# A perceiver block on one core: moved contexts, a split rope, an earlier product for the last keys, and another order of matmuls in self-attention

## The chip, the cores and the metric

One core of a Trainium2 chip runs the whole block in one launch. The metric is device time in microseconds, as the median of the runs; a profiled execution shows where that time lies. TensorE (PE) multiplies into PSUM, VectorE (DVE), ScalarE (ACT) and GpSimd (POOL) work on SBUF (the first two on PSUM also), SyncE (SP) issues all transfers. Engines run their own instruction streams in program order and wait for each other through semaphores.

## The reference

64 batches of 32 tokens with 256 features, and 64 contexts of 257 rows with 64 features. Three residual blocks follow each other, each behind a layer norm:

```python
x = x + xattn(layernorm(x), ctx, Wq, w_kc_q, w_kc_kv, W_qr, W_kr, Wo)   # 16 heads, rope, 257 keys
x = x + attn(layernorm(x), q_w, kr_w, down_w, upk_w, upv_w, o_w)        # 32 heads, 8 groups, causal, 32 keys
x = x + (silu(layernorm(x) @ w_gate.T) * (layernorm(x) @ w_up.T)) @ w_down.T
```

Cross attention is, per batch and head: query = rope((x Wq) w_kc_q) W_qr, scores against rope(ctx) W_kr, softmax over 257 keys, context = weights times rope(ctx), then w_kc_kv and Wo. Everything is float32.

## The kernel before

The 2048 tokens are 16 tiles (NT) of 128. Four stages follow each other.

**Folds.** For each of 8 pairs of heads (p, lines 1083 to 1114) TensorE multiplies weights together (A = Wq times w_kc_q, SM = W_qr times W_kr, W2 = w_kc_kv times Wo), and between these it does the layer norm transposes of the first tiles and, from p = 2 on, the queries of tile 0 (`pre_units`): a unit is an even and an odd step of `step` with `has_q` alone.

**Cross attention** (`x_tiles`, `step(t, p, ...)`, 8 steps p per tile t). Step p does scores for item p of tile t (a batch and half of the heads), transposes the weights of step p - 1 and multiplies the values of step p - 2, and beside them computes a piece of the queries of tile t + 2: in even steps six products of 128x256 into `QB(0)` (column block c = 0), in odd steps twelve (c = 1, 2) into `QB(1)`, each block of float32 split in high and low parts (`product`, lines 953 to 960). In TensorE's order a step is: scores (L989), products (L957 to L959), in step 2 also the output projection of the tile before (L1016) with the part of the last key (L1020), transposes of weights (L1027), a transpose that spreads the reciprocals (L1035), values (L1047), and in even steps the query group (L1073).
VectorE in a step: the context of the step before (L1380, PSUM product times reciprocals), the maximum of the scores (L1385), a piece of the layer norm of tile t - 1 for the next stage (`norm`), the rope's three products (L1399, L1400, L1404) over all columns of the step, reciprocals (L1355), more norm. GpSimd adds the rope's products (L616), ScalarE makes the exponentials (L788) and empties PSUM. The norm has 11 parts of which three run per step from p = 3 on; the last (L1298) writes the normalised rows, TensorE transposes them in step 7 (L970).
The 257th key doesn't fit the 128-wide chunks. In tile 0, odd steps, TensorE forms `LK` = last keys times W2 for two pairs of heads (L1056), ScalarE copies it to `gs`, SyncE stores it to `last_keys` in DRAM (`save_last`) and loads it back tile by tile (`load_last`, L524), the first time after the loads for item 9.

**Self-attention** (`s_step(u, r, ...)`, 8 tiles u of 256 tokens, 8 steps r each). A step has queries and keys of one half group (30 or 24 products into `QS`), then scores of two steps before (L1174, sixteen matmuls 64 columns wide), transposes of weights of three steps before (L1181), values of four steps before (L1192, again 64 wide, against a block diagonal `bd` that ScalarE fills in L892), and at times values' and output projections. Softmax runs over VectorE (L1502, L1508, L1524, L1528), GpSimd (L709, L716) and ScalarE (L899); the rope over VectorE (L1496, L1511, L1516) and GpSimd (L701, keys in L699), then ScalarE masks the keys (L876, L880).

**Feed forward** (`f_step`), which the change doesn't touch.

PSUM has eight banks of 512 columns; the order of all groups is written out by hand, and a group waits before it writes a bank that another engine still reads.

## Time and profile before

| | us |
|---|---|
| median of three runs | 1140.52 (1139.74 to 1141.77) |
| the profiled execution | 1140.06 |
| its span, first to last instruction | 1138.3 |
| folds, until the first scores | 82.1 |
| sixteen tiles of cross attention | 82 to about 619 |
| self-attention | about 619 to 987 |
| feed forward | the rest |

The trace gives each instruction's start and length. Ends of matmuls are modelled and overlap the next start, so the distance from one start to the next is what a group takes. A row "L1174 ... x16" merges sixteen records. "[1.27 <-ACT words L799]" behind a row is the engine's idle time before it, and what ended it. VectorE was busy 828.0 us, GpSimd 635.4, ScalarE 567.5.

### The profile page before, as it was taken

Reading aid. Unit: us, or ns where it says so; the run is one execution under the profiler, and the core shown is the slowest. Engines: PE = TensorE matmul, PEld = TensorE weight load, DVE = VectorE, ACT = ScalarE, POOL = GpSimd, SP = SyncE. Lnnn points to the kernel's source line nnn. Section 1 sums busy time; section 2 is a strip of 40 time slices with the busy share of each in tenths; the row PEclk is TensorE's granted clock in tenths of the full one; section 3 lists DMA queues with packets and bytes.
Section 4 is the critical chain, followed back from the end, with each engine's and each line's share of the span. In section 5 each row is a group of like instructions: output and inputs, shape, how many; then the busy total and the mean of one; then the engine's idle time right before and its main releaser. Section 6 shows DMA issues by size and latency. Waiting matters only on the chain. (4 is left out here: it accounts for less than half of the span.)

```text
span 1138.3 us, 26320 instructions
## 1 busy us (share of the span) xinstructions
PE 1095.7 (96%) x9129; PEld 879.6 (77%) x9129; DVE 828.0 (73%) x1969; ACT 567.5 (50%) x1606; POOL 635.4 (56%) x985
## 2 busy tenths in 40 slices
PE   6989899999999999999988899999999999999998
PEld 5867577777777777777656688888888888799998
DVE  5767477777777777767764988787787789666674
ACT  3435344544454454444543676676666767622221
POOL 0257477666667766666774755555545546522221
PEclk8999899999999999999988999999999999999999
DMA  8303121211212121121421100000000000000000
GB/s 327 135 29 92 50 59 43 59 46 45 59 46 59 43 59 45 45 59 45 133 72 73 78 1 1 1 1 1 1 2 2 1 2 1 2 11 10 18 18 20
DMA packets 28511, 51.16 MB, mean 45 GB/s; under 512 B 3432, under 2 KB 17384, under 8 KB 26728
## 3 DMA queue, kind: packets, MB, share of 16 engines
q1 hardware_dynamic: 28392, 49.61, 13.9%
q8 instruction: 70, 1.15, 0.4%
q14 instruction: 49, 0.40, 0.1%
HBM read 46.45 MB, written 3.15 MB: 44 GB/s over the span
## 5 line engine op out<-in xcount | busy, mean ns | idle before, releaser
L957 PE MATMUL ps<-rounded 128*128 128x256 f32 (+1 forms) x1376 | 414.2, 301 | 3.0 <-ACT words L916 1.6
L959 PE MATMUL ps<-rounded 128*128 128x256 f32 (+1 forms) x1376 | 391.5, 285 | 0.0
L958 PE MATMUL ps<-rounded 128*128 128x256 f32 (+1 forms) x1376 | 391.4, 284 | 0.0
L957 PEld LDWEIGHTS ps<-rounded 128*128 128x128 f32 x1376 | 260.1, 189 | 71.1 <-issue 67.6
L959 PEld LDWEIGHTS ps<-rounded 128*128 128x128 f32 x1376 | 261.1, 190 | 1.4
L958 PEld LDWEIGHTS ps<-rounded 128*128 128x128 f32 x1376 | 260.9, 190 | 1.3
L616 POOL TENSOR_TENSOR words<-words 128x256 f32<-128x256 f32 (+1 forms) x128 | 128.6, 1005 | 171.9 <-DVE words L1404 171.0
L788 ACT ACTIVATE words<-ps,words 128x257 f32<-128x257 f32 x256 | 119.4, 472 | 175.0 <-DVE words L1385 169.6
L892 ACT COPY words<-ps 32x256 f32<-32x256 f32 x256 | 93.0, 363 | 53.3 <-PE ps L1181 51.0
L794 ACT COPY words<-ps 128x512 f32<-128x512 f32 x128 | 74.9, 585 | 68.6 <-PE ps L1027 67.1
L1399 DVE TENSOR_TENSOR words<-ps,words 128x256 f32<-128x256 f32 (+1 forms) x128 | 70.9, 554 | 49.9 <-PE ps L959 49.9
L1385 DVE TENSOR_REDUCE words<-ps 128x2 f32<-128x514 f32 x128 | 87.6, 685 | 23.8 <-PE ps L989 23.6
L701 POOL TENSOR_TENSOR words<-words 128x512 f32<-128x512 f32 x64 | 82.4, 1289 | 24.3 <-DVE words L1516 24.2
L750 POOL CAST rounded<-words 128x256 fp32r<-128x256 f32 x64 | 31.6, 494 | 113.8 <-DVE words L1588 113.8
L989 PE MATMUL ps<-words 64*128 64x257 f32 x512 | 91.3, 434 | 0.0
L1047 PE MATMUL ps<-words 128*64 128x128 f32 x1024 | 88.2, 289 | 0.0
L1027 PE MATMUL ps<-words 128*128 128x128 f32 x512 | 79.8, 279 | 6.3 <-ACT words L794 4.8
L709 POOL TENSOR_TENSOR words<-words 128x256 f32<-128x256 f32 x64 | 39.5, 617 | 79.9 <-DVE words L1508 78.2
L1496 DVE TENSOR_TENSOR words<-ps,words 128x768 f32<-128x768 f32 x64 | 52.5, 821 | 40.1 <-PE ps L959 40.0
L578 POOL TENSOR_TENSOR words<-words 128x514 f32<-128x514 f32 x64 | 76.0, 1187 | 0.0
L945 ACT ACTIVATE words<-ps 128x256 f32<-128x256 f32 x64 | 24.7, 386 | 101.7 <-PE ps L959 101.6
L1400 DVE TENSOR_TENSOR words<-ps,words 64x256 f32<-64x256 f32 (+1 forms) x128 | 71.6, 559 | 1.7
(125 smaller groups left out, 2017.2 us busy)
## 6 DMA issues: line engine op xcount, KB each, us to landing
words<-in_kvT SPq DMA_DIRECT2D x64, 257.0 KB, 2.6
words<-in_pairs SPq DMA_DIRECT2D x8, 1024.0 KB, 6.3
words<-in_kvn SPq DMA_DIRECT2D x64, 128.0 KB, 2.3
words<-in_x SPq DMA_DIRECT2D x2, 1024.0 KB, 9.7
words<-in_qS SPq DMA_DIRECT2D x1, 2048.0 KB, 8.2
words<-in_gu SPq DMA_DIRECT2D x2, 1024.0 KB, 9.2
words<-in_oS SPq DMA_DIRECT2D x1, 2048.0 KB, 7.8
out<-words SPq DMA_DIRECT2D x8, 256.0 KB, 2.1
```

Of the source, the lines that this page charges most:

```text
L578: nc.gpsimd.tensor_tensor(kraw[:, i], kraw[:, i], KCOS, ALU.mult).then_inc(kv_mul, 1)
L616: nc.gpsimd.tensor_tensor(m1[:, u, cols], m1[:, u, cols], m2[:, cols], ALU.add).then_inc(rope_added, 1)
L701: nc.gpsimd.tensor_tensor(rq[:, w % 2, g].rearrange("p (t c s) -> p c t s", c=2, s=32), a1, a2, ALU.add).then_inc(srope_added, 1)
L788: nc.scalar.activation(at[:, i, e], SC(t, p)[:, e], ACT.Exp, bias=nmax[:, i, e:e + 1], accum_out=rsum[:, i, e:e + 1]).then_inc(exp_done, 1)
L892: last = nc.scalar.copy(dst, TRS[32 * b:32 * b + 32].rearrange("p (k c s) -> p k c s", k=4, c=2))
L957: nc.tensor.matmul(o, wh, xh, start=first and j == 0, stop=False)
L958: nc.tensor.matmul(o, wh, xl, start=False, stop=False)
L959: ins = nc.tensor.matmul(o, wl, xh, start=False, stop=last and j == n - 1)
L989: last = nc.tensor.matmul(SC(t, p)[:, e], xq[rows, tp // 2, half, 4 * (tp % 2) + b], KT[rows, b], start=True, stop=True)
L1027: last = nc.tensor.transpose(TR[:, e, c * P:(c + 1) * P], at[:, 1 - i, e, c * P:(c + 1) * P], ident)
L1047: last = nc.tensor.matmul(CX[64 * e:64 * e + 64, :], kvn[:, slot, c], aT[:, i, e, c * P:(c + 1) * P], start=c == 0, stop=c == LC - 1)
L1385: nc.vector.reduce_max(nmax[:, i], SC(t, p), AX.X, negate=True).then_inc(mx_ready, 1)
```

## The change

- **Contexts in odd steps.** VectorE's context product leaves the front of even steps: an odd step n takes the context of step n - 1 at its front as before, and its own right behind the rope (in tiles without queries behind the reciprocals).
- **Odd projection roped in two parts.** The three query blocks have places of their own: c = 0 and 1 are the two halves of bank 0, c = 2 is half of bank 1. TensorE signals block 1 by itself (`qb_first`); VectorE ropes it with three products of 256 columns, signals `rope_first`, and ropes block 2 with three more. As bank 0 is shared, an odd product waits for the even rope of the same pair of steps (`rope_mul`, n + 16 for n + 15), and an even one for block 1 of the odd rope.
- **Norm over two tiles.** Two parts a step from p = 3 on; in step 0 of the next tile VectorE makes a bias from mean and reciprocal deviation, ScalarE the normalised rows (Identity with scale and bias), and TensorE transposes them in step 1. The last tile keeps three parts a step and ends in step 7.
- **Last keys at the beginning.** Loads, rope and transpose of the last keys come with the first folds (p = 1), `LK` is formed in odd steps 3 and 7 of the units among the folds, `gs` has four parts, and three of the four saves stand ahead of SyncE's first loads of keys, the fourth at m = 5. `klT` lies where `klraw` was, cleared by GpSimd.
- **Self-attention: transposes first.** In TensorE's step the transposes of weights stand ahead of the scores, which are followed by the values.

Declarations of semaphores and of places, and blocks that only move, are cut:

```diff
@@ -235,8 +236,8 @@
-def QB(i):
-    return ps[:, 1, :] if i else ps[:, 0, 0:FT]
+def QB(c):
+    return ps[:, c // 2, c % 2 * FT:c % 2 * FT + FT]
...
@@ -474,6 +478,8 @@
     sp.dma_start(xres[:, NT // 2:], xt[:, NT // 2:]).then_inc(ld_x[1], 16)
+    sp.dma_start(klraw[0:64], a["kvn"][:, 0, LC]).then_inc(ld_l, 16)
+    sp.dma_start(klcos[0:64], a["ncos"][0:1, LC].to_broadcast([64, P])).then_inc(ld_l, 16)
     sp.dma_start(XCOS, a["xcos"]).then_inc(ld_tab, 16)
...
@@ -527,8 +532,8 @@
     for m in range(4, 60):
-        if m in (6, 7, 8, 9):
-            save_last(m - 6)
+        if m == 5:
+            save_last(3)
         load_keys(m, m % 2)
@@ -658,15 +663,17 @@
-    split_x_lo(0, 0)
-    pre_units(step, 0, XP - 1)
     pool.wait_ge(ld_l, 32)
...
     last.then_inc(kl_ready, 1)
+    pool.wait_ge(kl_ready, 1)
+    nc.gpsimd.memset(klT, 0.0).then_inc(klT_zero, 1)
+    split_x_lo(0, 0)
+    pre_units(step, 0, XP - 1)
     pool.wait_ge(fold_done, 4 * (XP - 1))
@@ -797,14 +804,19 @@
             nc.scalar.copy(rsp[:, i], RB).then_inc(rb_evac, 1)
-        if is_tile(t, 0) and i:
-            act.wait_ge(g_done, p // 2 + 1)
-            if p > 4:
-                act.wait_ge(g_saved[p // 2 % 2], 16)
-            nc.scalar.copy(gs[:, p // 2 % 2], LK).then_inc(g_evac, 1)
-        if p == 7 and has_a and has_prev:
-            lnT_out(t + NT, t - 1, 6)
+        if isinstance(t, int) and t < 0 and p % 4 == 3:
+            k = 2 * t + 4 + p // 4
+            act.wait_ge(g_done, k + 1)
+            nc.scalar.copy(gs[:, k], LK).then_inc(g_evac, 1)
+        if has_a and isinstance(t, int) and (is_tile(t, NT - 1) and p == 7 or p == 0 and t > 1):
+            k = t - 1 if p else t - 2
+            act.wait_ge(lnT_done, NT + k)
+            wait_alone(act, ln_bias, k + 1, act_tick)
+            nc.scalar.activation(hn[:, 0], xres[:, k], ACT.Identity, bias=nbias, scale=rstd[:, 0]).then_inc(hn_ready, 1)
+        if has_a and (is_tile(t, NT - 1) and p == 7 or p == 1 and t > 1):
+            lnT_out(t + NT if p == 7 else t + NT - 1, t - 1 if p == 7 else t - 2, 6)
         if has_a and tp % 2 and p == 3 and not is_tile(t, NT - 1) and not is_tile(t, NT - 3):
...
@@ -992,7 +1005,10 @@
             j = 4 * (tp % 2) + p // 2
-            at_least(pe, rope_mul, n + 15)
+            if i:
+                pe.wait_ge(rope_mul, n + 16)
+            else:
+                at_least(pe, rope_first, 4 * t + p // 2 + 8)
             if isinstance(t, int) and t < 0:
@@ -1004,13 +1020,17 @@
                 cols = slice(c * P, (c + 1) * P)
-                last = product(QB(i)[:, (c - i) * FT:(c - i + 1) * FT],
+                last = product(QB(c),
                                [(A[0][:, kc, j, cols], A[1][:, kc, j, cols]) for kc in range(KD)],
                                [(x[:, 0, kc], x[:, 1, kc]) for kc in range(KD)])
+                if c == 1:
+                    last.then_inc(qb_first, 1)
             last.then_inc(qb_done, 1)
...
             pe.wait_ge(cx_evac, 8 * t)
+            if t > 1:
+                pe.wait_ge(lnT_evac, t + NT - 1)
             pe.wait_ge(q_ready, 4 * t + 8 if not isinstance(t, int) else min(64, 4 * t + 8))
@@ -1048,22 +1068,19 @@
             last.then_inc(av_done, 1)
-        if is_tile(t, 0) and i:
-            pe.wait_ge(q_ready, p // 2 + 8)
-            if p == 1:
-                pe.wait_ge(klT_evac, 1)
-            nc.tensor.matmul(LK, klT, W2[:, p - 1:p + 1].rearrange("p r d -> p (r d)"), start=True,
+        if isinstance(t, int) and t < 0 and p % 4 == 3:
+            j = 4 * (t + 2) + p // 2
+            pe.wait_ge(q_ready, j)
+            nc.tensor.matmul(LK, klT, W2[:, j - 1:j + 1].rearrange("p r d -> p (r d)"), start=True,
                              stop=True).then_inc(g_done, 1)
-        if p == 7 and has_a and has_prev:
-            pe.wait_ge(q_ready, 4 * t + 11 if not isinstance(t, int) else min(64, 4 * t + 11))
-            ln_transposes(t + NT, 0, 6)
+        if has_a and (is_tile(t, NT - 1) and p == 7 or p == 1 and t > 1):
+            pe.wait_ge(q_ready, min(64, 4 * t + p // 2 + 8))
+            ln_transposes(t + NT if p == 7 else t + NT - 1, 0, 6)
         if i == 0 and (has_q or is_tile(t, NT - 2) and p == 0) and not (is_tile(t, -2) and p == 0):
-            if p == 0 and has_prev:
-                pe.wait_ge(lnT_evac, t + NT - 1)
-            if is_tile(t, 0) and p or is_tile(t, 1) and p == 0:
-                pe.wait_ge(g_evac, (8 * t + p) // 2)
+            if isinstance(t, int) and (t < 0 or t == 0 and p == 0) and p % 4 == 0:
+                pe.wait_ge(g_evac, 2 * t + 4 + p // 4)
             j = (4 * (tp % 2) + p // 2 + 7) % 8
@@ -1110,6 +1127,11 @@
             first_rows(2 * p - 1)
+        if p == 1:
+            pe.wait_ge(kl_ready, 1)
+            nc.tensor.transpose(LKT, kl[0:64], ident[0:64, 0:64]).then_inc(klT_done, 1)
+        if p == 2:
+            pe.wait_ge(klT_evac, 1)
         if p > 1:
...
@@ -1160,6 +1180,13 @@
             last.then_inc(sqk_done, 1)
+        if alive(r, 3, cur, prev):
+            pe.wait_ge(sweights_ready, n - 2)
+            at_least(pe, bd_act, n - 3)
+            for e in range(2):
+                last = nc.tensor.transpose(TRS[:, e * P:(e + 1) * P], sm[:, 1 - g, e * P:(e + 1) * P], ident)
+            last.then_inc(strans_done, 1)
         if alive(r, 2, cur, prev):
...
@@ -1354,31 +1374,46 @@
-        def norm(slot):
-            part = 3 * (p - 3) + slot
-            if has_prev and has_a and 3 <= p <= 6 and slot < 3 and part <= LN_STEPS:
-                if part == 0:
-                    wait_alone(dve, op_evac, t, dve_tick)
-                ln_part(part, t - 1, t - 1)
-        if (p >= 3 and has_a) or (p < 3 and has_prev):
-            dve.wait_ge(av_done, n - 2)
-            if p == 3:
+        def context(m, t, p, tp, i):
+            dve.wait_ge(av_done, m - 1)
+            if p == 2:
                 at_least(dve, op_done, t)
-            b, half = x_item((p + 5) % 8)
+            b, half = x_item((p + 6) % 8)
             dst = ctxT[:, 4 * half:4 * half + 4, 32 * b:32 * b + 32]
-            dve.wait_ge(rb_evac, n - 2)
-            if p == 2:
+            dve.wait_ge(rb_evac, m - 1)
+            nc.vector.tensor_tensor(dst, CX.rearrange("p (g s) -> p g s", g=4),
+                                    rsp[:, i].rearrange("p (g s) -> p g s", g=4), ALU.mult).then_inc(cx_evac, 1)
+            if p == 1:
...
                                         ALU.mult).then_inc(ae_ready, 1)
-            nc.vector.tensor_tensor(dst, CX.rearrange("p (g s) -> p g s", g=4),
-                                    rsp[:, 1 - i].rearrange("p (g s) -> p g s", g=4), ALU.mult).then_inc(cx_evac, 1)
+        def norm(slot):
+            last = is_tile(t, NT - 1)
+            if has_prev and has_a and p >= 3:
+                part, k = (3 * (p - 3) + slot, t - 1) if last else (2 * (p - 3) + slot, t - 1)
+                if slot < (3 if last else 2) and part < LN_STEPS:
+                    if part == 0:
+                        wait_alone(dve, op_evac, t, dve_tick)
+                    if part == 3 and k:
+                        dve.wait_ge(hn_ready, NT + k)
+                    ln_part(part, k, k)
+            if has_a and slot == 0 and (last and p == 7 or p == 0 and t > 1):
+                k = t - 1 if p else t - 2
+                wait_alone(dve, ln_step, LN_STEPS * (k + 1), dve_tick)
+                nc.vector.tensor_scalar(nbias, mv[:, 0, 0:1], rstd[:, 0], -1.0, ALU.mult,
+                                        ALU.mult).then_inc(ln_bias, 1)
+        if i and ((p >= 3 and has_a) or (p < 3 and has_prev)):
+            context(n - 1, t, p - 1, tp, 0)
         if has_a:
@@ -1386,25 +1421,38 @@
-            dve.wait_ge(qb_done, n + 17)
             at_least(dve, rope_added, n + 15)
...
                 at_least(dve, qt_done, 4 * t + p // 2 + 7)
-            cols, cs, m = (slice(FT, CH * FT), slice(1, CH), CH - 1) if i else (slice(0, FT), slice(0, 1), 1)
-            q, r1v, r2v = (v.rearrange("p (c b s) -> p c b s", c=m, b=2 * BT)
-                           for v in (QB(i), m1[:, u, cols], m2[:, cols]))
-            cos = XCOS[:, cs].unsqueeze(2).to_broadcast([P, m, 2 * BT, 32])
-            sin = XSIN[:, cs].unsqueeze(2).to_broadcast([P, m, 2 * BT, 32])
-            nc.vector.tensor_tensor(r1v, q, cos, ALU.mult)
-            nc.vector.tensor_tensor(r2v[0:64], q[64:128], sin[0:64], ALU.mult)
-        if p == 0 and has_a:
+            for c in (1, 2) if i else (0,):
+                if c == 1:
+                    dve.wait_ge(qb_first, 4 * t + p // 2 + 9)
+                else:
+                    dve.wait_ge(qb_done, n + 17)
+                cols = slice(c * FT, (c + 1) * FT)
+                q, r1v, r2v = (v.rearrange("p (b s) -> p b s", b=2 * BT)
+                               for v in (QB(c), m1[:, u, cols], m2[:, cols]))
+                cos = XCOS[:, c].unsqueeze(1).to_broadcast([P, 2 * BT, 32])
+                sin = XSIN[:, c].unsqueeze(1).to_broadcast([P, 2 * BT, 32])
+                nc.vector.tensor_tensor(r1v, q, cos, ALU.mult)
+                nc.vector.tensor_tensor(r2v[0:64], q[64:128], sin[0:64], ALU.mult)
+                if p == 0 and has_a:
+                    reciprocals()
+                last = nc.vector.tensor_tensor(r2v[64:128], q[0:64], sin[64:128], ALU.mult)
+                if c == 1:
+                    last.then_inc(rope_first, 1)
+            last.then_inc(rope_mul, 1)
+        elif p == 0 and has_a:
             reciprocals()
-        if has_q:
-            nc.vector.tensor_tensor(r2v[64:128], q[0:64], sin[64:128], ALU.mult).then_inc(rope_mul, 1)
+        odd_values = i and ((p >= 2 and has_a) or (p < 2 and has_prev))
+        if odd_values and has_q:
+            context(n, t, p, tp, 1)
         norm(1)
...
             reciprocals()
+        if odd_values and not has_q:
+            context(n, t, p, tp, 1)
         if p == 2 and (is_tile(t, NT - 2) or is_tile(t, NT - 1)):
...
```

## Rows read from the trace of the kernel before

**Rows 1.** The page, its first part: busy time, share and instructions of each engine.

```profile
PE 1095.7 (96%) x9129; PEld 879.6 (77%) x9129; DVE 828.0 (73%) x1969; ACT 567.5 (50%) x1606; POOL 635.4 (56%) x985
```

**Rows 2.** Windows: busy us (instructions) of each engine, granted clock, DMA share, GB/s.

```profile
60.00:82.00 22.00, 18.10 (x115) 12.58 (x113) 13.54 (x28) 6.41 (x20) 11.78 (x14) 1.00 0.04 13
...
115.00:148.00 33.00, 28.66 (x204) 20.70 (x202) 17.67 (x48) 11.54 (x37) 16.41 (x31) 0.90 0.18 53
...
346.00:379.00 33.00, 32.73 (x261) 24.34 (x260) 24.69 (x62) 15.74 (x53) 23.80 (x43) 1.00 0.18 51
```

**Rows 3.** Timeline, one step of self-attention: start, length, engine, line, tiles, shapes.

```profile
799.79 0.28 PE L958 MATMUL ps<-rounded 128*128 128x256 f32 x1
...
799.90 0.28 PE L959 MATMUL ps<-rounded 128*128 128x256 f32 x1
...
800.11 0.69 PE L1174 MATMUL ps<-words 128*64 128x64 f32 x16
...
800.73 0.44 PE L1181 MATMUL ps<-words 128*128 128x128 f32 x2
...
801.10 1.08 PE L1192 MATMUL ps<-words 128*64 128x256 f32 x8
```

**Rows 4.** Timeline, self-attention: the work behind the weights of two steps.

```profile
795.09 0.69 PE L1174 MATMUL ps<-words 128*64 128x64 f32 x16
...
804.14 1.49 ACT L892 COPY words<-ps 32x256 f32<-32x256 f32 x4
...
804.65 0.62 POOL L716 TENSOR_TENSOR words<-words 128x256 f32<-128x256 f32 x1
...
805.86 0.69 PE L1174 MATMUL ps<-words 128*64 128x64 f32 x16
```

**Rows 5.** Timeline, cross attention in its steady part: an odd and an even step.

```profile
302.83 0.60 PE L1027 MATMUL ps<-words 128*128 128x128 f32 x4
...
303.26 0.27 PE L1035 MATMUL ps<-words 128*128 128x128 f32 x1
...
304.44 0.68 DVE L1404 TENSOR_TENSOR words<-ps,words 64x512 f32<-64x512 f32 x1
...
305.52 0.60 PE L1027 MATMUL ps<-words 128*128 128x128 f32 x4
305.59 0.29 DVE L1380 TENSOR_TENSOR words<-ps,words 128x128 f32<-128x128 f32 x1
...
306.03 0.30 PE L1035 MATMUL ps<-words 128*128 128x128 f32 x1
...
307.38 0.42 DVE L1404 TENSOR_TENSOR words<-ps,words 64x256 f32<-64x256 f32 x1
...
308.35 0.39 PE L957 MATMUL ps<-rounded 128*128 128x256 f32 x1
```

**Rows 6.** Timeline, folds: VectorE's even rope, and TensorE's odd product after it.

```profile
63.68 0.42 DVE L1404 TENSOR_TENSOR words<-ps,words 64x256 f32<-64x256 f32 x1
...
63.71 0.39 PE L957 MATMUL ps<-rounded 128*128 128x256 f32 x1
```

**Rows 7.** Timeline, tile 0: TensorE's product for the last keys and the next scores.

```profile
87.37 1.02 PE L1056 MATMUL ps<-words 128*128 128x512 f32 x2
88.33 0.70 PE L989 MATMUL ps<-words 64*128 64x257 f32 x4
```

**Rows 8.** Timeline, tile 1: the load of the last keys and its reader.

```profile
126.74 1.15 SPq L524 DMA_DIRECT2D words<-last_keys  x2
...
128.99 1.19 PE L1020 MATMUL ps<-words 64*128 64x256 f32 x2 [4.31 <-DMA words<-last_keys]
```

**Rows 9.** Groups by line: count, busy us, mean ns, idle us before them and releaser.

```profile
L788 ACT ACTIVATE words<-ps,words 128x257 f32<-128x257 f32 x256 | 119.4, 472 | 175.0 <-DVE words L1385 169.6 <-POOL words L629 5.4
...
L876 ACT ACTIVATE words<-words 128x256 f32<-128x256 f32 x64 | 32.7, 511 | 52.7 <-POOL words L699 52.3
...
L945 ACT ACT_TABLE_LOAD x1 | 1.3, 1283 | 0.0
```

51 lines of the change are left out of this document (23 added, 28 removed).

## Prediction

> **What bounds the kernel now.** The page comes first: TensorE is busy 1095.7 us, 96% of the span [rows 1]. So only two things shorten this kernel: idle stretches of TensorE, and time inside its busy share that isn't streaming. The table of windows says where idle time is left: a tile of cross attention shows almost none (32.73 of 33), the stretch 60:82 ahead of tile 0 lacks 3.9 us, and 115:148 lacks 4.3 and ran at a mean clock of 0.90 [rows 2]. The rest has to be read in the timeline, from the start of one group of matmuls to the start of the next, because the modelled ends overlap and hide waits. The profiled execution took 1140.06 us against a median of 1140.52; I sum changes against the former and state the forecast for the median, 0.4 us higher.
>
> **Self-attention, transposes ahead of the scores.** In one step the last two products start at 799.79 and 799.90, the scores (L1174, 64 columns wide) at 800.11, the transposes (L1181, 128 wide) at 800.73, the weighted values (L1192, 64 wide) at 801.10, then the next product [rows 3]. Products follow each other at 0.12 us, so the scores at 800.11 start 0.09 us late; four transposes that stay in one shape take 302.83 to 303.26, 0.107 each [rows 5], so the two here should take 0.21 and take 0.37. Each change between 128 and 64 columns thus costs some 0.15 us (0.09 to 0.10 before the first matmul, 0.05 to 0.06 in it). The old order changes four times a step: product to scores, to transposes, to values, to product. The new one changes twice: product and transposes are both 128 wide, scores and values both 64. That is 2 x 0.15 = 0.30 us a step; the lower bound is the 0.16 seen around the transposes alone. The Trainium skill (TensorEngine Tiling (Array Packing), Key Properties) says that changing the tiling mode, and not merely the tile, drains TensorE; by that rule too two drains a step go, and the surplus in the rows agrees with it.
>
> Does TensorE get to use it? The new first group needs two things: weights from GpSimd (L716) and a TRS buffer that ScalarE (L892) has emptied. In the odd step L892 ends at 804.14 + 1.49 = 805.63, against the even product's end at 805.86: 0.23 of cover; L716 ends at 805.27, 0.59 of cover [rows 4]. That chain starts two steps earlier, with the even product whose scores started at 795.09 [rows 4], over VectorE, GpSimd (L699) and ScalarE (L876 to L904): 10.54 us. TensorE would come for it after 10.77 - 2 x 0.30 - 0.09 (the transposes start 0.09 earlier than the scores did) = 10.08. It stalls some 0.5 us. The stall lengthens the next pair, which then just fits; the other two pairs of the eight steps hold a value projection and have a microsecond more. So an eight-step tile gains 8 x 0.30 - 0.5 - 0.1 = 1.8 us. Six full tiles: 10.8; the first (bound by VectorE's weight splitting) and the last (ScalarE prepares gate weights) 1.2 together. **-12 us**, bounds -5 (0.16 a step, less the stalls) and -18 (0.30 in nearly every step).
>
> **Cross attention, steady tiles.** In even steps TensorE waits between transposes and the broadcast transpose (L1027 to L1035): 0.51 us at 305.52 against 0.43 at 302.83, because L1035 needs the context product L1380 (305.59 + 0.29 = 305.88), which VectorE takes up only after the rope (L1404, 304.44 + 0.68), a piece of norm and the reciprocal [rows 5]. Between 145 and 545 us this gap is 0.49 or more in 36 of 48 even steps (three of a tile's four, the row's 0.51 among them, up to 0.87), 4.3 us in all over 12 tiles; before every second output projection another 0.27 on the same product, and 0.03 after each late L1035. That is 0.55 us a tile. The change runs the context right behind the rope in the odd step, and starts the rope after 6 of 12 products instead of 12. Six operations of 0.42 (L1404's short form [rows 5]) replace three of 0.69: 0.45 us more work, 0.6 earlier start, so the context ends about 0.5 us earlier than now: the gap closes. Taking L1298 off VectorE and adding a small bias operation cancels against those 0.45. **New wait:** since QB(0) and QB(1) now share bank 0, TensorE's odd products wait for the whole even rope. In steady tiles the rope ends at 307.38 + 0.42 = 307.80 and the product starts at 308.35 [rows 5]: 0.55 of cover, kept since the even step's maximum isn't behind a context any more. 13.5 tiles x 0.55: **-7.5 us**, bounds -3 and -9. Behind this new wait on TensorE's queue stands everything of the odd step; all of VectorE's chain waits for that.
>
> **The same wait before tile 0.** In the units interleaved with the folds no scores stand between even and odd product. There the even rope ends at 63.68 + 0.42 = 64.10, but the product starts at 63.71 [rows 6]: the new wait costs 0.45 with its latency. Five units repeat that; the first has not even a query group between, and waits for a whole rope, three operations of 0.42 and 0.3 of latency: 1.6; the other two nearly nothing. +3.9, all on the path, since TensorE runs from unit to unit without a stall there. Of the 3.9 us that 60:82 lacks [rows 2], part is TensorE waiting for the sums of odd ropes; ropes in two parts and a moved matmul in between take an estimated 0.5 off. **+3.4.**
>
> **Last keys.** Four L1056 leave tile 0: from 87.37 to the next group 0.96, in the three other steps 1.06 [rows 7]: -4.1. They come back in the folds, 0.85 to 0.9 each behind 128-wide products: +3.5, less 0.1 for the transpose of the keys, which moves to where TensorE waits for first statistics. Their copies, saves and two early loads are hidden (SyncE's loads of the first keys are now queued behind the third save and so behind the sixth unit; GpSimd asks for them only after the seventh. Were they late, TensorE would wait at tile 0's first scores). **-0.7.** The stall behind them does not go: TensorE sits 4.31 us before L1020 for the transfer issued at 126.74 [rows 8], and that issue is still queued behind the key load for item 9, which GpSimd releases in the same step. The granted clock then fell (0.90 mean in [rows 2]); I leave both as they are, with 3 us either way for where the low clock falls.
>
> **Norm.** Ten parts spread 2 a step instead of 3, and ScalarE forms the normalised rows (Identity with scale and bias; the nearest row is L876, 0.51 us) where it waits for the next maximum: 175.0 us of idle ahead of 128 steps' exponentials, 1.4 a step [rows 9]. No load of function tables comes with it: L876, a scaled copy, alternates with exponentials, and the program has one load at its start and the one for L945 [rows 9]. The Trainium skill (ScalarE: Activation LUTs, Table sets) puts identity into every set as filler, so by it there is none either. Transposes move from step 7 to step 1: same cost. **0.**
>
> **Sum:** -12 - 7.5 + 3.4 - 0.7 = -16.8: 1140.06 - 16.8 = 1123.3, for the median **1123.7 us**. All terms at their good ends give 1112, at their poor ends 1138; they will not coincide, so the likeliest case alone spans 1116 to 1131.
>
> **Rivals.**
> 1. *The drain isn't what is saved.* If the surplus around L1174 and L1181 belongs to these groups and not to the changes, or ScalarE's chain binds every pair, self-attention gains 3 to 4 us, not 12: 1132. For: cover of 0.23 us. Against: it has 1.1 in two pairs of four. 12%.
> 2. *The stall at 124.6 us goes too.* If GpSimd reaches the key sum earlier, up to 4.3 us and about 3 of low clock vanish: 1117. Against: GpSimd has a backlog in that step. 8%.
> 3. *Slower: the new bank wait binds in the steady tiles.* TensorE's odd product waits for the even rope. If VectorE, whose odd step now has 0.45 us more, reaches the even rope more than 0.55 us later than today, each of 55 pairs pays the rest; at 0.9 us later it is 55 x 0.35 = 19 us, with the 7.5 lost: 1150. It decides from 0.72 us on, where 55 x 0.17 eats the other 9.3. Against: the context moved away from the even step's front and norm parts thinned out. 6%.
> 4. *A table load per norm.* Two loads of 1.28 us and the operation of 0.51, less 1.4 of idle [rows 9]: 14 tiles x 1.7 = 24 us: 1148. 3%.
> My forecast 71%.
>
> **How the numbers follow.** The range 1115 to 1133 holds the forecast's own span and rivals 1 and 2 in part or whole. A measurement here tells about 0.2% (2.3 us). Faster: forecast, 1 and 2 without their tails, 0.88. Slower: 3 and 4, 0.09. Same: the tails, 0.03.
>
> **What would show it.** L1181 starts 0.12 us after the last product and L1174 to L1192 takes about 0.52; product to product falls from 5.74 to about 5.45, except for one stall of 0.5 on L892 in eight steps. In the steady tiles L1027 to L1035 is 0.43 in every step and a tile takes about 32.6 us for 33.2. Tile 0 starts near 89 us for 82.1 and each odd fold product waits for L1404's successor. L1020 still waits 4 us for last_keys. Wrong would be: TensorE waiting for VectorE before odd products in the steady tiles, table loads in ScalarE's list, or 64-wide groups that cost as much without a change of shape.

## The result, and the profile after

The changed kernel took 1131.72 us (median of ten timed executions, 1130.14 to 1136.84) against 1140.45 us for the kernel before (1138.64 to 1141.77): ratio 0.9934, 95% interval [0.9919, 0.9949]. That is faster by 8.7 us in the medians and by some 7.5 us by the ratio, where 16.8 were forecast. The profiled execution took 1134.2 us with a span of 1132.4.

Line numbers from here on are those of the changed kernel, or of the run that a section is about, where the kernel before isn't named. The first part of the changed kernel's page, to be read beside [rows 1]:

```profile
PE 1076.8 (95%) x9129; PEld 876.0 (77%) x9129; DVE 846.6 (75%) x2160; ACT 575.9 (51%) x1621; POOL 635.2 (56%) x986
```

and its table of windows, beside [rows 2]:

```profile
60.00:82.00 22.00, 19.67 (x144) 15.16 (x142) 14.03 (x34) 8.54 (x26) 6.02 (x6) 1.00 0.18 55
115.00:148.00 33.00, 28.66 (x222) 21.55 (x222) 20.18 (x54) 13.66 (x45) 19.15 (x35) 0.95 0.15 42
346.00:379.00 33.00, 33.00 (x271) 24.89 (x270) 26.26 (x76) 17.01 (x55) 24.32 (x43) 1.00 0.20 52
```

TensorE's busy time fell by 19 us, yet the span by only 5.9: idle time came in. A steady tile has none left (33.00 of 33), so the new idle time is elsewhere. Where it is shows when the span is cut at the first scores, at the starts of the output projections (L1036) and of self-attention's weighted values (L1212):

| stretch, us | before | after | change | forecast |
|---|---|---|---|---|
| to tile 0's first scores | 82.14 | 93.90 | +11.8 | +6.9 |
| to the first output projection | 38.82 | 35.21 | -3.6 | -4.1 |
| to the second | 40.55 | 38.44 | -2.1 | in the next |
| twelve tiles more | 396.70 | 387.84 | -8.9 | -7.5 |
| to the first weighted values | 76.32 | 76.84 | +0.5 | 0 |
| first to last weighted values | 357.36 | 353.65 | -3.7 | -12 |
| rest | 146.39 | 146.53 | +0.1 | 0 |

The sum is -5.9 in this pair of executions. The ten executions of the changed kernel order by granted clock: 1130.1 to 1130.4 us at a mean of 0.991 (four), 1130.9 at 0.987, 1132.6 to 1134.4 at 0.985 (three), 1136.7 and 1136.8 at 0.980; the profiled one had 0.985, that of the kernel before 0.987. Two rows of the forecast are off: the stage before tile 0, and self-attention.

**Self-attention.** The timeline of the changed kernel: a stalled step (transposes at 791.61), the way from it to the next one (802.38), and a step without a stall; [rows 3, 4] show the old order:

```profile
791.61 0.41 PE L1188 MATMUL ps<-words 128*128 128x128 f32 x2 [0.30 <-ACT words L905]
...
792.68 0.42 DVE L1549 SCALAR_TENSOR_TENSOR words<-ps,words 128x256 f32<-128x256 f32 x1 [0.37 <-PE ps L1201]
...
796.47 0.73 POOL L706 TENSOR_TENSOR words<-words 128x256 f32<-128x256 f32 x1 [0.36 <-DVE words L1563]
...
797.24 0.51 ACT L889 ACTIVATE words<-words 128x256 f32<-128x256 f32 x1 [1.39 <-POOL words L706]
...
799.96 0.42 ACT L912 ACTIVATE words<-words 128x256 f32<-128x256 f32 x1
...
800.75 1.49 ACT L905 COPY words<-ps 32x256 f32<-32x256 f32 x4
...
802.38 0.41 PE L1188 MATMUL ps<-words 128*128 128x128 f32 x2 [0.28 <-ACT words L905]
...
813.86 0.28 PE L972 MATMUL ps<-rounded 128*128 128x256 f32 x1
813.98 0.38 PE L1188 MATMUL ps<-words 128*128 128x128 f32 x2
814.29 0.69 PE L1201 MATMUL ps<-words 128*64 128x64 f32 x16
814.81 1.03 PE L1212 MATMUL ps<-words 128*64 128x256 f32 x8
```

At 813.98 the transposes start 0.12 us after a product: no switch to pay there, as forecast, and from the scores (814.29) to the weighted values it is 0.52 us. At 802.38 they wait for ScalarE, which has yet to empty the buffer that they write (L905, until 800.75 + 1.49 = 802.24). The view of waits from 660 to 980 us (six tiles and most of the last) counts this:

```profile
PE ps L1188 <- ACT words L905: 5.9, 13, 2.4
PE ps L1188 <- POOL words L723: 1.8, 3, 0.7
```

Twelve of the thirteen are of 0.3 us, two in each tile; the one of 2.4 us is in the last tile:

```profile
971.80 0.41 PE L1188 MATMUL ps<-words 128*128 128x128 f32 x2 [2.43 <-ACT words L905]
```

**Before tile 0.** The timeline of the first unit, and the view of waits from 20 to 100 us:

```profile
31.15 0.42 DVE L1442 TENSOR_TENSOR words<-ps,words 64x256 f32<-64x256 f32 x1
...
31.62 0.58 PE L970 MATMUL ps<-rounded 128*128 128x256 f32 x1 [1.39 <-DVE words L1442]
```

```profile
PE ps L970 <- DVE words L1442: 4.9, 8, 1.4
PE ps L1090 <- POOL words L621: 1.7, 1, 1.7
```

The first line is the bank wait of [rows 6], once in each of eight units. Other waits of this stretch got shorter. In the kernel before, the same view has

```profile
PE ps L1073 <- POOL words L616: 3.1, 2, 2.8
PE ps L970 <- DVE words L1432: 1.9, 1, 1.9
```

where the changed kernel has 1.7 (L1090, the query group) and 1.6 (the layer norm transposes): 1.7 us less, so that 3.2 us are new. In the same stretch the granted clock stayed low for longer. Windows 15:40 of the kernel before, then of the changed one (columns as in [rows 2]; the granted clock stands third from the end):

```profile
15.00:40.00 25.00, 21.44 (x142) 18.27 (x142) 19.95 (x61) 9.29 (x22) 4.15 (x5) 0.80 0.69 265
```

```profile
15.00:40.00 25.00, 20.02 (x107) 16.05 (x107) 17.95 (x60) 8.15 (x20) 4.54 (x7) 0.66 0.61 235
```

A mean of 0.80 is 25 x 0.20 / 0.5 = 10 us at half clock (1.2 GHz), 0.66 is 17 us. In 60:90 the changed kernel has 0.94, another 3.4 us, and the one before 1.00.

**Steady tiles and last keys.** From the transposes of weights to the transpose that spreads the reciprocals (the broadcast transpose) it now takes 0.43 us in even steps too, against 0.51 [rows 5], except in the step behind each output projection, where it is 0.49 as before; the wait of 4 us behind the first output projection stays, as forecast [rows 8]:

```profile
319.85 0.60 PE L1047 MATMUL ps<-words 128*128 128x128 f32 x4
320.28 0.27 PE L1055 MATMUL ps<-words 128*128 128x128 f32 x1
...
137.07 0.93 PE L1040 MATMUL ps<-words 64*128 64x256 f32 x2 [4.34 <-DMA words<-last_keys]
```

### The profile page after: what moved, and what is told of

Its sections match the earlier page's. It is cut to its first block, busy times and chain, and to the rows that moved or that the text cites. A ratio compares the mean times of both kernels' runs of the same rounds, so it can differ in the third digit from the quotient of the medians.

```text
span 1132.4 us, 26523 instructions
## 1 busy us (share of the span) xinstructions
PE 1076.8 (95%) x9129; PEld 876.0 (77%) x9129; DVE 846.6 (75%) x2160; ACT 575.9 (51%) x1621; POOL 635.2 (56%) x986
## 3 DMA queue, kind: packets, MB, share of 16 engines
q8 instruction: 70, 1.15, 0.4%
## 4 chain that ended last, share of the span: by engine, by line
PE 74%; DVE 9%; ACT 8%; issue 4%; POOL 4%; DMA 1%; DVEq 0%; ACTq 0%; SPq 0%; POOLq 0%
PE ps L970 14%; PE ps L972 11%; PE ps L971 11%; PE ps L1002 6%; PE ps L1067 6%; PE ps L1036 5%; PE ps L1047 5%; PE ps L1090 4%; PE ps L1201 3%; PE ps L1212 2%; ACT words L905 2%; ACT words L893 2%; DVE words L1563 2%; ACT words L889 1%; PE ps L1188 1%
## 5 line engine op out<-in xcount | busy, mean ns | idle before, releaser
L905 ACT COPY words<-ps 32x256 f32<-32x256 f32 x256 | 93.0, 363 | 28.9 <-PE ps L1188 26.7
L1438 DVE TENSOR_TENSOR words<-ps,words 128x256 f32<-128x256 f32 x192 | 81.1, 423 | 26.3 <-PE ps L972 21.1
L1439 DVE TENSOR_TENSOR words<-ps,words 64x256 f32<-64x256 f32 x192 | 81.7, 426 | 2.6
L1442 DVE TENSOR_TENSOR words<-ps,words 64x256 f32<-64x256 f32 x192 | 80.2, 418 | 2.8
```

Source lines behind the costliest of these rows:

```text
L905: last = nc.scalar.copy(dst, TRS[32 * b:32 * b + 32].rearrange("p (k c s) -> p k c s", k=4, c=2))
L1439: nc.vector.tensor_tensor(r2v[0:64], q[64:128], sin[0:64], ALU.mult)
```

## The experiments

Ratios are against the kernel before, measured beside each group of runs; the changed kernel itself stands at 0.9934. Places are from the profiled execution of each.

**1. Self-attention, scores first again** (`s_scores_first`).

```diff
-                if alive(r, 3, cur, prev):
-                    ...
                 if alive(r, 2, cur, prev):
                     ...
+                if alive(r, 3, cur, prev):
+                    ...
```

> The changed kernel with one part undone: in self-attention each step again computes the scores before the transposes; all else as changed. Theory A (what the trace of the changed kernel shows): the new order saves 0.29 us in each step, but in the even steps 0 and 2 of a tile the transposes now wait 0.45 us for the softmax, so the saving is -1.15 us per tile of eight steps; undone, the time rises by 3 to 4.5 us, to about 1135.5 us (0.9957 of the kernel before), and the two stalls are gone. Theory B (the forecast): the order is worth 12 us, so 1143 to 1144 us. Theory C (the order is worth nothing, and the -3.7 us of the stage come from elsewhere): 1131.7 us, ratio 0.993.

1136.38 us, 0.9973 [0.9956, 0.9989]: 4.4 us more than the changed kernel. A tile of eight steps takes 45.85 us again, against 44.70, and the view of waits over 660 to 980 us, which had thirteen waits for L905, has one. Theory A. The new order is worth some 4 us, not 12 (first to last weighted values 357.3 us against 353.65; a stretch of low clock in the first tile of the changed kernel's execution hides another 1.2): the forecast's largest term was three times too big.

**2. The mixed order** (`s_mixed`).

```diff
-                if alive(r, 3, cur, prev):
+                if alive(r, 3, cur, prev) and not (prev and r in (0, 2)):
                     ...
                 if alive(r, 2, cur, prev):
                     ...
+                if alive(r, 3, cur, prev) and prev and r in (0, 2):
+                    ...
```

> The changed kernel, but in self-attention's steps 0 and 2 of a tile (from the second tile on) the scores stand before the transposes again; in the six other steps the transposes stay first. Theory A: the stall of 0.45 us exists because in these two steps the transposes are reached before the softmax that they need, and everything behind them (the scores, and through them the next softmax) is late by it; with the scores first there no step stalls, each of the pairs (0,1) and (2,3) takes 0.29 us less than the 10.76 us that it takes now (saved in its odd step), so 0.5 to 0.6 us per tile, 4 to 5 us in all: about 1127.5 us, ratio 0.9886. Theory B (a closed loop of transposes, ScalarE, scores, VectorE and back sets 10.76 us for such a pair, whatever the order within it): no gain or a loss of up to 1 us against the changed kernel, 1131.7 to 1133 us, and a stall shows up at the transposes of the odd step instead.

1129.61 us, 0.9901 [0.9874, 0.9928], an interval that overlaps that of the changed kernel; the tile takes 44.20 us, 0.50 less than with transposes first throughout, and this is the firmer figure. Its waits over 660 to 980 us (L1188 and L1208 are the two places of the transposes):

```profile
PE ps L1188 <- POOL words L723: 0.9, 2, 0.5
...
PE ps L1208 <- ACT words L905: 0.5, 2, 0.3
```

and a step 0 or 2 in its timeline, where scores come 0.21 us after the last product and transposes 0.62 us later:

```profile
801.18 0.28 PE L972 MATMUL ps<-rounded 128*128 128x256 f32 x1
801.39 0.69 PE L1201 MATMUL ps<-words 128*64 128x64 f32 x16
802.01 0.44 PE L1208 MATMUL ps<-words 128*128 128x128 f32 x2
802.37 1.08 PE L1219 MATMUL ps<-words 128*64 128x256 f32 x8
```

So two steps that pay the two switches (2 x 0.29) run the tile faster than two steps that stall. Theory B, a loop that sets 10.76 us for a pair whatever its order, is out: such a pair now takes 10.5. The gain is at the lower end of what theory A gave (0.5 to 0.6 us a tile), and the time 2 us above its figure.

**3. The last keys loaded earlier** (`last_keys_earlier`).

```diff
-                if m == 9:
+                if m == 7:
                     load_last(0)
                     load_last(1)
```

> The changed kernel, but the two first loads of the last keys' products from DRAM (tiles 0 and 1) stand in SyncE's queue two key blocks earlier (they are issued at about 121 us instead of 134.7 us). The last matmul of the first output projection waits 4.34 us for such a load in the changed kernel, as in the one before, and the clock falls to half for 3.4 us behind it. Theory A: the wait goes and the low clock with it, 4.3 us and some 1.0 to 1.7 us of the half-speed stretch: 1125.5 to 1127.5 us, ratio 0.987 to 0.989. Theory B: what follows (the evacuation of the projection, the transposes' wait) is bound by VectorE's or GpSimd's chain anyway, and only 1 to 2 us of it are got: 1130 us, ratio 0.991.

1126.94 us, 0.9878 [0.985, 0.9905]. The two loads are issued at 120.82 us, L1040 waits for no transfer any more, and first to second output projection takes 32.49 us, the length of any other tile, instead of 38.44: 5.95 us, of which 4.3 are the wait; the other 1.6 fit the 3.4 us at half clock behind it, which are gone too. Theory A. This wait stood in [rows 8] of the kernel before, and it alone is worth 0.0056 of the time, where the whole change brought 0.0066.

**4. The odd projection's parts in the opposite order** (`odd_second_first`).

```diff
-                    for c in (1, 2) if i else (0,):
+                    for c in (2, 1) if i else (0,):
+                        if c == 1:
+                            pe.wait_ge(rope_mul, n + 16)
```

with the same order in VectorE's rope, and an even projection waits for the whole odd rope.

> The changed kernel, but the two parts of an odd step's projection are computed, and roped, in the opposite order: first the column block that has bank 1 to itself, then the one that shares bank 0 with the even projection; an even projection then waits for the whole rope of the odd one before it. Theory A: the wait of the first odd product for the even rope (the same bank) in the weight folds, 4.9 us over eight waits with the longest of 1.4 us at half clock, is covered by the other product (0.7 us at full clock), which takes 3 to 5 us off the stage before the first tile (first scores at 89 to 91 us, not 93.9), with the steady tiles unchanged at 32.5 us: 1127 to 1129 us, ratio 0.988 to 0.990. Theory B: the wait comes back at the even product behind the odd rope in the steady tiles (0.1 to 0.5 us per pair of steps, 48 pairs or more), which costs 5 to 20 us: 1135 to 1150 us.

1141.93 us, 1.0024 [1.001, 1.0038]. Both theories hold, each in its stage: first scores at 86.02 us instead of 93.90, and tiles of 33.53 us instead of 32.48, where the view of waits over 170 to 560 us now has

```profile
PE ps L970 <- DVE words L1441: 9.9, 35, 0.3
```

1.05 us in each of a dozen tiles and more outweighs the 7.9. Turning the order round moves the wait: before tile 0 the six bank waits of 0.4 to 0.5 us are gone and the first is halved (1.39 to 0.69 us), and a wait of the next even product for the odd rope comes in the tiles.

**5. The odd rope whole again** (`odd_rope_whole`): bank 1 for both of its column blocks, no wait for the even rope.

```diff
-            return ps[:, c // 2, c % 2 * FT:c % 2 * FT + FT]
+            return ps[:, 1, (c - 1) * FT:c * FT] if c else ps[:, 0, 0:FT]
...
-                    if i:
-                        pe.wait_ge(rope_mul, n + 16)
-                    else:
-                        at_least(pe, rope_first, 4 * t + p // 2 + 8)
+                    at_least(pe, rope_mul, n + 15)
```

> The changed kernel with one part undone: the odd projection is roped in one part again (three operations of 0.69 us, started after both products), and has bank 1 to itself, so no product waits for the even rope; contexts in odd steps, norm and last keys as changed. Theory A (bank wait and its stretch of low clock cost 7.9 us ahead of tile 0; the parts bring little in the tiles, since three operations of 0.69 end about when six of 0.42 do that start 0.6 us earlier): first scores near 86 us, tiles 32.5 to 32.7 us, 1124 to 1127 us, ratio 0.988. Theory B (the parts are what closes the gap in the tiles): tiles of 33 us or more, 1131 us or more.

1128.0 us, 0.9908 [0.9876, 0.994]. First scores at 83.95 us, tiles of 32.49 to 32.55 us. Theory A in the places, while the time is above its 1124 to 1127. By the ratios it gives 0.0026, 3 us, and the two intervals overlap; the profiled execution had little low clock (0.93 in 15:40), which probably not all have. The rope in two parts is thus worth 0.04 us a tile, and the bank wait that it brings costs more than that before tile 0.

**6. A context in every step again** (`contexts_each_step`).

```diff
-                if i and ((p >= 3 and has_a) or (p < 3 and has_prev)):
-                    context(n - 1, t, p - 1, tp, 0)
+                if (p >= 3 and has_a) or (p < 3 and has_prev):
+                    context(n - 1, t, p - 1, tp, 1 - i)
...
-                if odd_values and has_q:
-                    context(n, t, p, tp, 1)
```

> The changed kernel with one part undone: VectorE multiplies each context at the beginning of the step behind its values, one in every step, and no longer two in the odd steps; the odd rope stays in two parts, the norm as changed. Theory A (the forecast: the context behind a whole odd rope is what TensorE waits for in even steps): the gaps ahead of the broadcast transpose come back, and since an odd step of VectorE holds 0.45 us more rope than in the kernel before, they are no smaller than there: 33.1 to 33.6 us per steady tile, 8 to 16 us in all, 1140 to 1148 us. Theory B (the rope in two parts alone closes the gap): 32.5 us per tile and 1131.7 us.

1133.47 us, 0.9941 [0.9925, 0.9957], tiles of 32.48 us to the hundredth. Theory A, the forecast's, is out: the part that it credited with closing the gap can be undone for nothing. That the rope in two parts does it instead, as theory B says, isn't shown by this run alone; run 7 tells.

**7. Both undone** (`whole_and_contexts_each`): edits 5 and 6 together.

> The changed kernel with two parts undone at once: the odd rope in one part (bank 1 to itself), and a context in every step; what stays of the change in the steady tiles is the norm over two tiles and its rows formed by ScalarE. Undone alone, each of the two parts left the tile at 32.5 us. Theory A (either of the two is enough to close the gap ahead of the broadcast transpose, and with neither it is back): tiles of 33.0 to 33.3 us, 5.5 to 9 us in all, so 1133 to 1137 us, ratio 0.994 to 0.997. Theory B (it is the norm, whose pieces and 0.4 us operation stood ahead of the contexts on VectorE, that closes the gap): tiles of 32.5 us, 1128 us, ratio 0.990, as with the whole odd rope alone.

1126.74 us, 0.9901 [0.9878, 0.9923], tiles of 32.49 to 32.55 us. Theory B: the norm alone is enough to close the gap. VectorE's timeline shows how. First the kernel before, between its odd rope and the context of [rows 5]:

```profile
305.15 0.18 DVE L1280 BATCH_NORM_AGGREGATE words<-words 128x2 f32<-128x6 f32 x1
305.25 0.13 DVE L1355 RECIPROCAL words<-words 128x2 f32<-128x2 f32 x1
305.48 0.15 DVE L1282 TENSOR_SCALAR words<-words 128x1 f32<-128x1 f32 x1
```

then this kernel, from its odd rope to its context, and TensorE's broadcast transpose:

```profile
306.45 0.68 DVE L1434 TENSOR_TENSOR words<-ps,words 64x512 f32<-64x512 f32 x1
...
307.17 0.21 DVE L1307 TENSOR_SCALAR words<-words 128x1 f32<-128x1 f32 x1
...
307.30 0.15 DVE L1370 RECIPROCAL words<-words 128x2 f32<-128x2 f32 x1
...
307.37 0.27 DVE L1380 TENSOR_TENSOR words<-ps,words 128x128 f32<-128x128 f32 x1
...
307.90 0.27 PE L1050 MATMUL ps<-words 128*128 128x128 f32 x1
```

With three pieces of norm a step two of them lie between the rope (ends 305.12) and the context (starts 305.59, 0.47 later); with two a step it is one, and 0.24 us (307.13 to 307.37). The context ends at 307.64, 0.26 us before TensorE needs it; in the kernel before it ended at 305.88, and the broadcast transpose came at 306.03, where 305.52 + 0.43 = 305.95 was to be had.

**8. The norm undone** (`norm_undone`): three pieces a step in steps 3 to 6 and rows formed by VectorE again, contexts in odd steps and the rope in parts kept.

```diff
-                        part, k = (3 * (p - 3) + slot, t - 1) if last else (2 * (p - 3) + slot, t - 1)
-                        if slot < (3 if last else 2) and part < LN_STEPS:
+                    part = 3 * (p - 3) + slot
+                    if has_prev and has_a and 3 <= p <= 6 and slot < 3 and part <= LN_STEPS:
```

> The changed kernel with one part undone: the norm stands within one tile again, three pieces a step in steps 3 to 6 with its rows formed by VectorE, and its transposes in step 7. Contexts in the odd steps and the rope in two parts stay. With both of these undone and the norm as changed, a steady tile still took 32.5 us. Theory A (the norm alone closes the gap; contexts and rope in parts contribute nothing): the gap is back, 33.0 to 33.3 us a tile, 1138 to 1142 us, ratio 0.999 to 1.002. Theory B (the norm is enough, and so are the two other parts together, as the forecast had it): 32.5 to 32.6 us a tile, 1132 to 1133 us, ratio 0.993 to 0.994. Between them (each pays a share): 32.7 to 32.9 us.

1136.9 us, 0.9972 [0.9952, 0.9992], tiles of 32.55 and 32.80 us in turn, 32.68 on average: between the theories. The gap ahead of the broadcast transpose is closed here too (0.43 us), so contexts and rope in parts do close it, as forecast; what remains is 0.2 us a tile at other groups (query groups, the values ahead of one of them, the norm's transposes). Over twelve tiles that is 2.4 us; by the ratio this run is 4.3 us above the changed kernel, and the rest stays open.

**9. The norm's rows by VectorE** (`norm_rows_by_vectore`): run 7 with

```diff
-                        nc.vector.tensor_scalar(nbias, mv[:, 0, 0:1], rstd[:, 0], -1.0, ALU.mult,
-                                                ALU.mult).then_inc(ln_bias, 1)
+                        ln_part(LN_STEPS, k, k)
```

and without ScalarE's operation.

> The changed kernel with whole odd rope and a context in every step (32.5 us a tile, 0.9901), in which the normalised rows of a tile are formed by VectorE again (one operation of 0.42 us in step 0, in place of the bias operation there), not by ScalarE; the norm's ten other pieces stay at two a step. Theory A (it is the pieces at two a step, out of step 6 and away from the contexts, that count): tiles stay at 32.5 us, ratio 0.989 to 0.991. Theory B (it is the 0.42 us operation that VectorE lost): one step of eight gets late by up to 0.4 us, 32.7 to 32.9 us a tile, 3 to 6 us in all, ratio 0.993 to 0.996.

1127.82 us, 0.9888 [0.9861, 0.9915], tiles of 32.50 to 32.58 us: theory A. It is the thinner spread of the pieces, not the operation that VectorE lost (its place is step 0 here, not step 6, so spread and place were not told apart).

**10. The last keys in tile 0 again** (`last_keys_in_tile0`): products and copies back in its odd steps, the saves among the loads of tile 0.

> The changed kernel with one part undone: the four products of the last keys, their copies and their four saves are in tile 0's odd steps again, not in the units before it. Theory A (the forecast's terms): the stage before tile 0 gets 3.5 to 4 us shorter (first scores near 90 us), tile 0 3.6 to 4.1 us longer, first to second output projection stays 38.4 us: 1131 to 1132.5 us. Theory B (four matmuls of 512 columns and full precision in the units add to the low clock there): 1129 us, first scores below 89 us.

1134.92 us, 0.9954 [0.994, 0.9968]. First scores 3.6 us earlier (90.33), first output projection at the same 129.06, as theory A has it; the next 2 us come from the stretch behind it (40.42 us for 38.44), where the mean granted clock in 130:150 was 0.83 against 0.91. Run 1, whose code is the changed kernel's up to there, has the same 0.83 and 40.31 us, so this isn't due to the last keys. Moving them is no gain by itself; the median lies above the range of either theory, probably by low clock.

**11. The first unit swapped** (`first_unit_swapped`): edit 4 for the first unit ahead of tile 0 alone.

> The changed kernel, but in the first unit ahead of tile 0 alone the odd projection's two parts are computed and roped in the opposite order, so that its bank wait of 1.39 us (at 30.2 us, inside a stretch of low clock) is covered by the product of the other part. Theory A (that wait within the stretch is what keeps the clock low until 35 us, where it was high again at 29.4 us in the kernel before): the wait shrinks by 0.7 to 1.0 us, the first stretch of low clock ends by 29 us (10.2 us or less, not 17.1), and first scores start at 89 to 90.5 us, 3.4 to 4.9 us earlier. Theory B (the clock goes by something else): only the wait's 0.7 to 1.4 us are saved, the stretch still lasts 13.7 to 17.1 us, first scores at 92.5 to 93.2 us.

1131.79 us, 0.9939 [0.9921, 0.9958], first scores at 89.95 us. Its windows 15:40:

```profile
15.00:40.00 25.00, 21.05 (x120) 16.99 (x121) 19.14 (x62) 8.53 (x21) 5.27 (x8) 0.73 0.70 271
```

0.73 is 13.5 us at half clock, what theory B allowed; run 2, with the wait left in, has the same 0.73. The first scores are where theory A had them, because 60:90 ran at full clock this time. The median didn't move. Whether the first wait holds the clock down stays open.

**12. Two combinations.** `together` takes edits 2, 3 and, ahead of tile 0 only, 4; `best` takes edits 2, 3 and 5.

> The changed kernel with three edits at once: the mixed order of self-attention (scores first in steps 0 and 2), the two early loads of the last keys' products, and the opposite order of the odd projection's two parts, now in the units before tile 0 alone (from tile 0 on the order is the changed kernel's). If the three act on separate stretches, their gains add: first scores near 86 us (-7.9), first to second output projection 32.5 us (-6), self-attention's tile 44.2 us (-0.5), steady tiles 32.5 us as they are: 1131.7 - 7.9 - 6 - 3.7 = 1114 us, ratio 0.977. Rival: the loads of the first keys (issued at 86 to 99 us in the changed kernel) are late for a tile 0 that starts 8 us earlier, which gives 2 to 4 us back at its scores: 1117 us, ratio 0.980.

> The changed kernel with three edits: the odd projection roped in one part with bank 1 to itself (no wait of a product for the even rope), the mixed order of self-attention, the early loads of the last keys' products. Measured alone against the kernel before they stand at 0.9908, 0.9901 and 0.9878, the changed kernel at 0.9934; if the gains add, 0.9934 - 0.0026 - 0.0033 - 0.0056 = 0.982, about 1119.5 us. By the places in the traces (first scores at 84 to 87 us, first to second output projection 32.5 us, self-attention's tile 44.2 us) it would be 1131.7 - 5 - 6.3 - 3.7 = 1116.7 us, 0.979. Rival: the stretches of low clock move to other places and give back 3 us: 0.982 to 0.984, no better than the version with the opposite order in the units ahead of tile 0 (0.9818).

`together`: 1120.12 us, 0.9818 [0.9781, 0.9855]; the tiles, the second output projection and self-attention came out as expected, the stage before tile 0 at 88.53 us (0.73 in 15:40), and its stretch 560:640 ran at 0.85. The median is 6 us above the sum of the three gains. The rival, late loads of the first keys, is out: from first scores to the first output projection it takes 35.20 us, as in the changed kernel. `best`: 1117.91 us, 0.9816 [0.9797, 0.9834], first scores at 84.17 us, 32.58 us to the second output projection, 44.21 us a tile of self-attention, 0.93 in 15:40. It is 22 us faster than the kernel before and 14 faster than the changed one's median; 1.2 us of the gain are missing against the sum by places.

## Why the prediction was right or wrong

The direction was right and the sum about twice too big: self-attention gave a third of its term, a longer stretch of low clock before tile 0 took more, and the tiles of cross attention gave some back.

**Self-attention, -12 us: wrong, 4 measured** (run 1). The saving per step was right: 0.29 us in each free step. The Trainium skill (TensorEngine Tiling (Array Packing), Key Properties) says that a change of the tiling mode drains TensorE, and the trace agrees: two changes fewer, 0.29 us less. The stall was foreseen too, its place (L892, now L905) and its size (the transposes come 0.56 us after the last product where 0.12 is free, 0.44 late; 0.5 said). The step that failed is "The stall lengthens the next pair, which then just fits". The prediction let the chain to L892 start with the product, which stands ahead of the stalled transposes. But VectorE works in program order, and its softmax waits for the scores (L1549 at 792.68, 0.37 us idle), which stand behind them. Its rope follows the softmax, GpSimd's sum of the keys (L706) the rope, and ScalarE's L889 to L905 that sum; L905 ends at 802.24, and the transposes start at 802.38, 10.77 us after the stalled ones before (791.61). So the stall repeats: both pairs without a value projection stall, at 10.76 us each, which is what they took before (5.74 + 5.03). Eight steps save 8 x 0.29 us, the two stalled pairs lose their 0.58 each: 1.16 us a tile, measured 45.85 - 44.70 = 1.15. Over the six full tiles that is 6 us of the 10.8 forecast: five at 1.15, the sixth 0.4. The first tile and the last, put at 1.2 us of gain, cost some 2.5: the first 1.5 (1.2 of it a stretch of low clock: 48.48 us, 47.23 in run 3 without it), the last 0.9, with the wait of 2.4 us for L905. Rival 1's first half (the surplus isn't the switch) is refuted, its second (ScalarE's chain binds) holds for two pairs of four, and its 3 to 4 us were the outcome.

**Steady tiles, -7.5 us: right in size, wrong in cause.** Twelve tiles gave 8.9, the one before them 2.1, most of it with its shorter low clock (3.4 us at half clock for 6.8). Some of the size is luck: one of the three gaps a tile that the forecast counted, 0.49 us behind the output projection, didn't close; 0.1 us within each output projection and a wait ahead of every one of them, not of every second, made up for it. The forecast credited the gap to contexts and rope in parts. They do close it (run 8), but so does the norm without them (run 7), and the norm stood at "**0.**" in the sum. The failed step: pieces of norm were counted as VectorE's load, not by their place between rope and context, though the prediction itself named "a piece of norm and the reciprocal" there. Beside the new norm the other two parts are worth 0.04 us a tile (runs 5 and 7).

**The bank wait before tile 0, +3.4: right by itself, and its consequence left out.** Bank waits of 4.9 us over eight units against the 3.9 of the sum, and 1.7 us less of other waits against the 0.5: 3.2 us. The places give the same at equal clock. Two executions with the same code there differ in low clock alone: the changed kernel (17 + 3.4 us, first scores 93.90) and run 2 (0.73 in 15:40, 3.4 us less of it, 92.35), 1.55 us per 3.4. Run 4, with 3.5 us of these waits gone, had 10 us of low clock (0.80) and 86.02; run 2 had 17 in all, 7 more, for which 2 x 1.55 come off: 92.35 - 3.1 - 86.02 = 3.2 us for the wait. The other 4.7 of the 7.9 between the changed kernel and run 4 are low clock by this estimate, for which the prediction allowed "3 us either way" in its range and nothing in the sum.

**Last keys, -0.7: about right.** Run 10, with the same low clock up to tile 0, prices the move: 93.90 - 90.33 = +3.6 before tile 0 (3.4 forecast), 35.21 - 38.73 = -3.5 in it (-4.1): nothing in all. The stall behind them stayed, as forecast.

**Norm: no table load**, as forecast. The new operation (L817, fifteen times) comes amid exponentials, and ScalarE's groups show the two loads of before:

```profile
L817 ACT ACTIVATE words<-words 128x256 f32<-128x256 f32 x15 | 9.4, 625 | 0.0
...
L831 ACT ACT_TABLE_LOAD x1 | 1.3, 1283 | 0.7 <-PEq L1740 0.7
L958 ACT ACT_TABLE_LOAD x1 | 1.3, 1283 | 0.0
```

That is what the Trainium skill (ScalarE: Activation LUTs, Table sets) says of identity. Rival 3 (bank wait in the steady tiles) didn't come: from 170 to 560 us TensorE's products wait for no rope. It takes the opposite order (run 4) to bring such a wait there, 0.3 us in 35 places.

## What to carry to other kernels

When an operation is moved ahead of another on the busiest engine, follow what now stands behind it round the whole loop of engines, for every pair of steps: a stall that delays the producer of its own next release repeats, and it can be cheaper to keep the old order in just those steps (run 2). Credit a gain to what lies between the producer and its consumer on the engine that is late, piece by piece; where two or three parts of a change each close the same gap, undoing them one at a time shows nothing, and only undoing them together does. And price a wait that already stands in the profile before pricing the change: moving two loads in one queue (run 3) gave nearly as much as the whole of it.

## What was not expected of the hardware

Short waits of TensorE early on went with a longer low clock around them. Seven executions were profiled with a bank wait in every unit: six (the changed kernel, runs 1, 3, 6, 8 and 10) show 0.66 in the window 15:40, run 2 shows 0.73. Run 11, with the first wait alone reduced, has 0.73 too. Seven have no such wait, or not in every unit: 0.80 in the kernel before and in run 4, 0.73 in `together`, 0.86 in run 9, and 0.93 in runs 5, 7 and `best`. The row of run 5:

```profile
15.00:40.00 25.00, 20.40 (x147) 16.61 (x149) 21.04 (x62) 10.43 (x26) 6.55 (x9) 0.93 0.71 271
```

The same code gave 0.93 and 0.86 (runs 7 and 9 don't differ there), so part of this is chance; that the waits lower it is likely from the counts, not shown: two of the low stretches (run 2's and run 11's) ended by 29.9 us, before the first bank wait began (30.2 us at the earliest). Over nineteen timed executions of the kernel before (one group of runs, a line through all) the time rises by 0.8 us as the mean granted clock falls by 0.001.
